# Slot numbers stored at every second element for the place one-hots of a segment sum

**Profile.** How to read it: one execution, slowest core, us unless ns; L and a number is a source line. 1 busy time by engine, 2 the same in 40 slices (tenths; PEclk the granted TensorE clock), 3 DMA queues, 4 the chain that set the end, 5 groups by cost and what they waited for, 6 DMA issues and landing times.

```text
span 1633.1 us, 50715 instructions
## 1 busy us (share of the span) xinstructions
PE 1503.9 (92%) x17309; PEld 1372.0 (84%) x17309; DVE 1196.2 (73%) x3424; ACT 942.5 (58%) x2563; POOL 1040.4 (64%) x990
## 2 busy tenths in 40 slices
PE   7579999789999999999899989999988999999997
PEld 3368888779889899889899889988988888889996
DVE  9867775867856776867776666765654888888887
ACT  6379898787677677677578667766664000000005
POOL 1232687877777777777777777777777777730000
PEclk9679999999999999999999999999999999999998
DMA  9774566578888888888888888888887999988882
GB/s 325 272 256 144 174 192 195 176 231 276 258 272 270 267 276 268 261 265 271 257 266 271 266 264 264 261 271 264 263 261 233 306 316 319 316 257 228 227 229 79
DMA packets 348444, 410.96 MB, mean 252 GB/s; under 512 B 29821, under 2 KB 236796, under 8 KB 348060
## 3 DMA queue, kind: packets, MB, share of 16 engines
q1 hardware_dynamic: 282720, 262.25, 54.7%
q0 software_dynamic: 47952, 134.40, 22.3%
q10 hardware_dynamic: 17516, 11.07, 2.3%
HBM read 253.65 MB, written 153.95 MB: 250 GB/s over the span
## 4 chain that ended last, share of the span: by engine, by line
PE 35%; POOL 21%; DMA 15%; issue 11%; ACT 9%; DVE 6%; SPq 3%; DVEq 1%; ACTq 0%; POOLq 0%
POOL bounce L560 12%; DMA bounce<-rows,row_at 11%; PE p_sort L1241 8%; POOL bounce L570 8%; PE p_sort L1262 5%; PE p_sort L1264 5%; PE p_sort L1260 4%; DMA blk<-bounce 4%; PE p_raw L1241 3%; PE p_y L1241 3%; ACT rows L671 2%; DVE onehot L1024 2%; ACT rows L670 2%; SPq L491 2%; ACT step L624 2%
## 5 line engine op out<-in xcount | busy, mean ns | idle before, releaser
L560 POOL DMA_INDIRECT bounce<-raw,raw_at x606 | 650.0, 1073 | 184.7 <-issue 182.3
L1264 PE MATMUL p_sort<-byte,place 128*128 128x128 bf16 x4032 | 716.4, 220 | 0.0
L1262 PE MATMUL p_sort<-byte,place 128*128 128x128 bf16 x4032 | 716.1, 220 | 0.0
L1024 DVE TENSOR_TENSOR onehot<-node_iota,blk 128x596 f32<-128x596 f32 x529 | 412.2, 779 | 256.8 <-PE p_y L1241 135.4
L1260 PE MATMUL p_sort<-data,place 128*128 128x129 bf16 x3015 | 540.2, 224 | 8.7 <-DVE place L1015 6.8
L570 POOL DMA_INDIRECT bounce<-rows,row_at x336 | 366.4, 1091 | 155.8 <-issue 75.7
L1262 PEld LDWEIGHTS p_sort<-byte,place 128*128 128x128 bf16 x4032 | 397.5, 99 | 8.4 <-issue 0.3
L1264 PEld LDWEIGHTS p_sort<-byte,place 128*128 128x128 bf16 x4032 | 391.7, 97 | 0.0
L1015 DVE TENSOR_SCALAR place<-slot_iota,slot_f 128x512 bf16<-128x512 f16 x1008 | 319.2, 372 | 59.9 <-PE p_sort L1264 58.0
L1241 PE MATMUL p_sort<-onehot,blk 128*128 128x149 f32 x2232 | 324.8, 298 | 13.7 <-DVE onehot L1024 9.9
L1241 PEld LDWEIGHTS p_sort<-onehot,blk 128*128 128x128 f32 x2232 | 297.6, 190 | 40.9 <-issue 33.1
(11 more groups left out here) (218 smaller groups left out, 1369.8 us busy)
## 6 DMA issues: line engine op xcount, KB each, us to landing
blk<-bounce SPq DMA_DIRECT2D x529, 258.0 KB
data<-in_edge_attr_dram SPq DMA_DIRECT2D x167, 384.0 KB
raw<-in_edge_attr_dram SPq DMA_DIRECT2D x81, 384.0 KB
bounce<-zeros SPq DMA_DIRECT2D x5, 2064.0 KB, 19.2
bounce<-raw,raw_at POOLq DMA_INDIRECT x606
raw<-in_edge_attr_dram ACTq DMA_DIRECT2D x20, 384.0 KB
bounce<-zeros SPq DMA_DIRECT2D x22, 258.0 KB, 4.6
bounce<-zeros POOLq DMA_DIRECT2D x21, 258.0 KB, 4.6
```

Of the source, the lines that this page charges most:

```text
L560: pool.indirect_dma_start(out=bounce_e[:, :], out_offset=bass.IndirectOffsetOnAxis(ap=raw_at[:, n:n + 1], axis=0), in_=raw[:, n // T % RGR ...
L1024: nc.vector.tensor_tensor(onehot[:, n % 2, :, :], node_iota[:, :].unsqueeze(1).to_broadcast([P, C, W]), keys.to_broadcast([P, C, W]), ALU. ...
L1262: nc.tensor.matmul(lower(g, k), lhsT=lhsT, rhs=byte1[:, g % SORTS, t, :], start=(t == 0), stop=False)
L1264: last = nc.tensor.matmul(lower(g, k), lhsT=lhsT, rhs=byte0[:, g % SORTS, t, :], start=False, stop=(t == T - 1))
```

**Starting point.**

| what | before |
|---|---|
| median of 3 runs | 1634.11 us (1632.19 to 1635.09) |
| the profiled execution | 1634.76 us, span 1633.1 us |
| PE, DVE, ACT, POOL busy | 1503.9, 1196.2, 942.5, 1040.4 us |
| place one-hots (L1015), 1008 of them | 319.2 us, mean 372 ns |
| block one-hots (L1024), 529 | 412.2 us, mean 779 ns |
| indirect writes of raw edges (L560), 606 | 650.0 us, mean 1073 ns, median 962 ns |
| indirect writes of sorted rows (L570), 336 | 366.4 us, mean 1091 ns |

**Task.**

```
agg = segment_sum(edge_attr, src, num_segments=6250)     # [6250, 128], src is not sorted
h   = concat([x, agg], axis=1) @ W1 + b1                 # [6250, 256]
out = layernorm(x + h @ W2 + b2, axis=-1)                # [6250, 128]
```

**Patch.** The table of slot numbers gets a last dimension of two, so that each number is stored twice side by side. The comparison reads the first of each pair, with a step of two elements of 16 bits. What is compared and what is written stay the same.

```diff
-        slot_iota = sb("slot_iota", [P, C, P], f16)
+        slot_iota = sb("slot_iota", [P, C, P, 2], f16)
...
-            nc.gpsimd.iota(slot_iota[:, :, :], [[1, C], [C, P]], base=0, channel_multiplier=0,
+            nc.gpsimd.iota(slot_iota[:, :, :, :], [[1, C], [C, P], [0, 2]], base=0, channel_multiplier=0,
                            allow_small_or_imprecise_dtypes=True)
...
                 for t in range(T):
-                    last = nc.vector.tensor_scalar(place[:, g % SORTS, t, :], slot_iota[:, :, :].rearrange("p k r -> p (k r)"),
+                    last = nc.vector.tensor_scalar(place[:, g % SORTS, t, :], slot_iota[:, :, :, :].rearrange("p k r h -> p (k r) h")[:, :, 0],
                                             slot_f[:, g * T + t:g * T + t + 1], None, ALU.is_equal)
```

**After the run.** Change in run time: +4.0%.

The change makes the kernel slower: 1692.93 us (1687.05 to 1703.34, 4 runs) against 1633.15 us (1625.06 to 1635.09, 4 runs), a ratio of 1.0405 with a 95% interval of 1.037 to 1.044. The profiled execution has a span of 1690.7 us, 57.6 us more than before. The prediction had 1642 us with a range up to 1672.

The account below looks back on a forecast made before the run. GpSimd's indirect writes were taken to set the pace from 175 to 1449 us. The sum was 1634 us, plus 5 us from VectorE's busy stretch at 110 to 150 us, plus 3 us of held writes: 1642 us, between 1626 and 1672.

Parts of the forecast that it names:

- The rate: VectorE's place comparisons: the step of two drops them to the middle rate, 0.27 to 0.53 ns per element, 0.13 us more each.
- VectorE's time is off the path: VectorE, busy 743 of 1082 us during about 900 comparisons, fits 120 us more into its idle time.
- GpSimd sets the pace from 175 to 1449 us: GpSimd's indirect writes and the fixed gaps between them fill 1269 of 1274 us there.
- The hold: GpSimd's indirect writes: longer comparisons may hold up a third of 915 by another 0.01 us or so, about 3 us.
- The early stretch: VectorE, 110 to 150 us: 13 groups at 0.4 us more, about 5 us, start GpSimd's full stretch that much later.
- The iota: Building the slot table: the larger iota adds about half a microsecond ahead of everything.
- A comparison at the slowest rate: VectorE: 0.4 us more per comparison, needing 1108 of 1082 us; kernel about 1700 us; chance 12 per cent.
- The strongest opposite: Slower comparisons leave GpSimd's accesses alone; writes 0.02 us shorter on average, 18 us less, about 1620 us; faster given 0.17.

**Why the prediction missed: the held writes were taken for a small thing.**

The main cause of the loss is that the slower comparisons hold up GpSimd's indirect writes, which pace the kernel. The writes took 1064.4 us in all instead of 1016.4, 48 us more, out of a growth of the span of 57.6 us; 284 of the 317 writes that met a comparison were held, 62.8 us, against 25 of 153 and 3.3 us before. In each of the eight traces of this case, before, after and six experiments, the stretch from the first raw write to the last, less what the writes in it were held, is 1165 to 1169 us, while the stretch itself goes from 1250 to 1335 us and the hold from 81 to 169 us. Two of the three comparisons of each group put to the slowest rate by letting them add up their output too, at which they held 3 of the 321 writes that met one, took VectorE from 1196 to 1441 us busy and the kernel from 1631.9 to 1616.6 us.

- **The rate.** The prediction read from three kinds of VectorE operations that a table read with a step of two would fall from the fastest rate to the middle one, 0.13 us more for each comparison. Right: 0.124 us more, 372 to 495 ns. The Trainium skill's "VectorE: DVE Perf Modes", under "What auto-detection actually checks", names step ±1 and 16-bit elements as what the packed mode needs, and both ports of SBUF as the mode that is left for one source; by that the loss is from four elements a cycle to two, and the trace agrees, with starts 396 ns apart in a run of comparisons instead of 263. A packed table of 32-bit numbers, without any step, took the same 480 ns median, and the kernel 1689.3 us, 3.9% over before.
- **VectorE's time is off the path.** Right in itself: 125 us more fitted into its idle time. One comparison of each group slowed down to 740 ns by adding up its output, as much VectorE time as the change adds, left the kernel at 1629.6 us against 1631.9.
- **GpSimd sets the pace from 175 to 1449 us.** Right, and it should have led the rest of the sum: every hundredth of a microsecond on a mean write comes to 9 us over the 915 writes there.
- **The hold, the step that failed.** The prediction let a third of the 915 writes wait 0.01 us longer, 3 us in all; no row gave that size. In its place the time that writes were held grew by 48 us. The writes that meet a comparison and are held wait 0.22 us each, and 317 of 942 meet one where it was 153. The rows had shown a mean of 1.07 us over a usual 0.96, that is 114 us of holding, but not by whom: 69 us came from the block one-hots, which read two tensors, and 3 us from comparisons.
- **How long a comparison holds.** Of the writes that started while a comparison ran, in the trace of the change 271 of the 272 that came 0.1 us or more after its start were held, until it ended or the next one did, and 4 of the 21 that came earlier. Packed comparisons hold writes too, but in a shorter part of their 0.35 us: before the change they held 23 of the 26 that came 0.1 to 0.2 us in, for at most 0.12 us, 3 of the 69 that came earlier and none of the 59 that came later. The Trainium skill's "SBUF — State Buffer" has this under "SBUF: two separate sides", as the trap that VectorE blocks DMAs which GpSimd issues while it runs a two-port operation. The traces agree for the later starts at both rates, 271 of 272 and 23 of 26; for writes that start in the first 0.1 us they do not, 17 of 21 and 66 of 69 got through, so there the measurement decides. By the Trainium skill's mode rule above, the packed comparisons use both ports too.
- **Why so many writes fall into it.** A write that a block one-hot held lets the next one start a fixed time later, 1.14 us after the one-hot's end in the median before and 1.18 us after the change. In the median, the third comparison ran from 0.85 to 1.18 us after that end before, and from 1.07 to 1.55 us with the change. So 123 of the 175 writes that followed such a held one met the third comparison, and all were held, 28.2 us together; before it was 21 of 166, and one was held.
- **The early stretch.** The prediction gave 5 us to 110 to 150 us, where VectorE is busy 36 of 40 us. With the step kept and an iota that writes only the first number of each pair, the first raw write started at 170.8 us, against 171.3 before: nothing was lost there. With one comparison of each group at the slowest rate it started at 175.0 us, 3.7 us later.
- **The iota.** It was put at half a microsecond more; it took 5.73 us instead of 0.58, and all that waits for the constants, up to the first comparison, came 5.2 us later. With that short iota, of 0.70 us, the first comparison started at 71.4 us, and the kernel took 1688.8 us, still 3.4% over before. Of the 9.2 us by which the change delays the first raw write, the cause of the remaining 4 is not shown. With the short iota they are gone too; the granted clock of TensorE from 110 to 150 us, between its two levels of 1.2 and 2.4 GHz, was 0.86 of the upper one with the change, and 1.00 before and with the short iota.
- **The rivals named.** A comparison at the slowest rate was to cost 1700 us, as VectorE would be full; two of three at that rate, which left VectorE at 985 of 1082 us, made the kernel faster, and all three were not run. The strongest opposite, that slower comparisons leave GpSimd's accesses alone, holds for the slowest rate and not for the middle one: which rate it falls to decides the sign.

**What to carry to other kernels.**

When GpSimd's queue of indirect DMAs is never empty, look at what its writes take over their shortest time and at what VectorE runs as they start; that excess was on the path nearly one for one in all eight traces here. Judge a VectorE operation beside such a queue by whether it holds GpSimd, not by its own time: one of 0.48 us that holds can cost more than one of 0.74 us that does not. An off-path engine with time to spare can still be the wrong place to spend it.

**What the runs showed of the hardware.**

- The same comparison of 512 elements at three rates: packed 16-bit, 348 ns median, held 25 of 153 indirect writes, and 90 of 194 where the first comparison of the group was a slow one; at the middle rate, 480 ns, 284 of 317; with the sum of its output besides, 740 ns, none of 98 and 3 of 321.
- How many writes meet an operation depends on how the two engines fall in step. A copy at the middle rate, once per group and 486 ns long, met 92 writes and held 53 for 11.9 us, and cost 1.0%; three comparisons that grew by 0.4 us together cost over 3%. With the copy ahead of them, 98 of the 160 writes that followed one held by a block one-hot still met the third comparison, a packed one, but they started at most 0.04 us after it did, and none of them was held.
- An iota of GpSimd that writes each number twice (1024 elements, the innermost pattern two long) took 5732 ns; 512 numbers at every second element took 700 ns, and 512 in a row 582 ns.
